# A gated cross-attention block with LoRA on 8 cores: whole weight blocks, another first stage, another last layer

## The chip, the cores and the metric

One Trainium2 chip, eight cores. Each core computes one of the eight batch entries on its own; all read their own copy of the same weights. The time is the device time of the slowest core in microseconds.

## The reference

```python
# setup: x, ctx 8 x 128 x 512, all float32; H = 32 heads of DH = 128; D = 512
def _L0_xattn_ref(hidden_states, key_value_states, attention_mask, position_bias, ln_weight, w_q, w_k, w_v, w_out):
    x = _rmsnorm(hidden_states, ln_weight)
    h_q = (x @ w_q.T).reshape(b, lq, H, DH)
    h_k = (key_value_states @ w_k.T).reshape(b, lk, H, DH)
    h_v = (key_value_states @ w_v.T).reshape(b, lk, H, DH)
    score = jnp.einsum('bqhd,bkhd->bhqk', h_q, h_k) + position_bias[None]
    score = jax.nn.softmax(jnp.where(m, score, -jnp.inf), axis=-1)
    score = jnp.where(m, score, 0.0)
    attn = jnp.einsum('bhqk,bkhd->bqhd', score, h_v).reshape(b, lq, H * DH)
    return hidden_states + attn @ w_out.T

def _L0_ffn_ref(x, lora_A, lora_B, W, bias, lora_weights):
    h = jnp.einsum('bsd,nrd->nbsr', x, lora_A)                    # 8 adapters of rank 16
    coef = (SCALE * lora_weights)[:, None, None]
    lora_out = jnp.einsum('nbsr,nor->bso', h, lora_B * coef)
    return jnp.einsum('bsd,od->bso', x, W) + bias + lora_out

x = x + jnp.tanh(g_xattn[0]) * _L0_xattn_ref(_layernorm(x), ctx_4096, mask, ...)
x = x + jnp.tanh(g_ffn[0]) * _L0_ffn_ref(_layernorm(x), ...)
```

A core thus projects 128 tokens through 32 heads of keys, queries, values and output, 512 features each way, and then one 512 x 512 layer with a low-rank part.

## The kernel before

The weights come in 32 blocks of 1 MB: four kinds (k, q, v, o) for each of G = 8 groups of four heads. A block lies in one of `STAGES = 5` buffers of `stage`. Float32 products are made of the faster fp32r kind: ScalarE rounds the block to `w_hi` (L564), VectorE subtracts to get `w_lo` (L729), and TensorE multiplies hi by hi, lo by hi and hi by lo (L333): twelve products of 512 columns a block. `w_hi` and `w_lo` are rings of four blocks. The first ten blocks (`CHUNKED`) are loaded, rounded, split and used in chunks of 256 KB, and of the first 17 (`SHARED`) GpSimd splits one chunk of four (L263).

Each engine works through an order written out by hand. TensorE's is at L456 to L557, ScalarE's at L623 to L708, VectorE's at L779 to L895, SyncE's loads follow `STREAM`. A group runs `keys`, `turn_keys` (a transpose so that features lie on partitions), `queries`, `turn_queries`, `score`, softmax on VectorE and ScalarE, `turn_probs`, `attend`, `values`, `out_project`; group g's parts are spread over iterations g to g + 2 (L476 to L485). `score` and `attend` multiply in plain float32. SyncE loads a block into a buffer once its former block is split (L208).

At the start, x is normalised (L785 to L799), with the norm weights spread over the partitions by a product (L452). At the end the last output block is multiplied in two banks of 256 columns (`last_out`, L382); x2, its mean, y and the transposes follow, then `weights_on_hi`, `weights_on_lo` and `low_rank` (L521 to L557) for two banks, with LoRA's plain float32 product (L549) between them. Six idle products (`KEEP_WARM`) stand ahead of y's transposes.

Of the kernel before, what the change touches and what calls it, by code (L numbers as in the profile page):

```python
# [14 lines left out]
P = 128  # L32
# [8 lines left out]
WARM_UP = 6  # L41
STAGES = 5
RING = 4
CHUNKED = 10
SHARED = 17
LORA_AFTER = 6
KEEP_WARM = 6


def blocks_used(it):  # L50

    if it == 0:
# [12 lines left out]

def pool_chunk(n):

    return NC - 2 if n < CHUNKED else NC - 1


def his_through(n, chunks=NC):

    return NC * n + chunks if n < CHUNKED else NC * CHUNKED + n - CHUNKED + 1


def splits_through(n, chunks=NC):

    return (NC - 1) * n + chunks - (chunks > pool_chunk(n)) if n < CHUNKED else (NC - 1) * CHUNKED + n - CHUNKED + 1


def landed(n):

    return 16 * (n // STAGES - (CHUNKED - 1 - n % STAGES) // STAGES)


def gated_block(nc, x, ctx_t, mask, g_xattn, g_ffn, bias, ln_w, weights, lora_a, lora_bt, w_t, ffn_bias, lora_w, out):
    stack = ExitStack()
    with stack:
# [9 lines left out]

# [5 lines left out]
        x2_biased = sb("x2_biased", [P, D])  # L104
        result = sb("result", [P, D])
        xn_hi, xn_lo = sb("xn_hi_t", [P, NC, S], FP32R), sb("xn_lo_t", [P, NC, S], FP32R)
        cx_stage = sb("cx_stage_t", [P, NC, S])
        cx_hi, cx_lo = sb("cx_hi_t", [P, NC, S], FP32R), sb("cx_lo_t", [P, NC, S], FP32R)
        stage = sb("stage", [P, STAGES, NC, GF])
        w_hi, w_lo = sb("w_hi", [P, RING, NC, GF], FP32R), sb("w_lo", [P, RING, NC, GF], FP32R)  # L110
        k_tok, q_tok, v_tok = sb("k_tok", [P, GF]), sb("q_tok", [P, GF]), sb("v_tok", [P, GF])
        k_t, q_t = sb("k_t", [P, HG * S]), sb("q_t", [P, HG * S])
# [9 lines left out]
        ln_w_row, ones = sb("ln_w_row", [P, D]), sb("ones", [P, P])  # L122
# [819 lines left out]
```

## Time and profile before

| | |
|---|---|
| median of 3 runs | 152.88 us (152.59 to 153.25) |
| span of the profiled execution, slowest core (7) | 150.4 us |
| spans of all eight cores | 145.6 to 150.4 us |
| busy share PE / DVE / ACT / POOL | 90% / 79% / 71% / 41% |
| DMA | 38.42 MB, mean 255 GB/s over the span |

The profiled execution has no time of its own beside its span; 152.88 - 150.4 = 2.5 us is taken as what lies around a span. A busy PE is a record with modelled ends: products overlap, so the start-to-start distance of two products is what one costs. The shares are means over stages that differ, which is why the windows below are read. Idle time of an engine matters only where somebody waits for it.

### The profile page before, as it was taken

The numbers are of one execution on the slowest core, as the hardware profiler recorded it, in microseconds if no ns is written. First come the engines' busy times: TensorE is split into PE (matmuls) and PEld (weight loads), VectorE is DVE, ScalarE is ACT, GpSimd is POOL, SyncE is SP. The second block draws the span as 40 slices with busy tenths as digits, with TensorE's granted clock in tenths as the row PEclk, the third lists the DMA queues.
The fourth block names the chain that finished last, engine by engine and source line by source line (L and its number), as shares of the span: only waits on it lengthen the run. The fifth ranks groups of instructions, "written<-read, shape, count | busy, mean of one in ns | idle before, by whom it ended". The sixth has DMA issues, their size and how long they took to land.

```text
span 150.4 us, 2080 instructions; the slowest of 8 cores (145.6 to 150.4 us)
## 1 busy us (share of the span) xinstructions
PE 135.4 (90%) x692; PEld 106.3 (71%) x692; DVE 118.1 (79%) x130; ACT 106.7 (71%) x188; POOL 62.0 (41%) x46
## 2 busy tenths in 40 slices
PE   5288999899599999979998899999999997999992
PEld 5155556366287678758885688888878875889892
DVE  1159985539999977895999989969998968995472
ACT  3156777769538987689997894999799849994110
POOL 2006335534604251847995061008000992049630
PEclk9999999999959999999999999999999999999999
DMA  5799998799999999979892999999989999600002
GB/s 87 80 388 245 328 236 243 222 307 348 206 298 406 350 322 301 378 200 370 308 362 81 316 285 331 314 331 342 351 281 324 257 382 325 240 0 4 0 0 70
DMA packets 12252, 38.42 MB, mean 255 GB/s; under 512 B 1873, under 2 KB 2129, under 8 KB 9426
## 3 DMA queue, kind: packets, MB, share of 16 engines
q1 hardware_dynamic: 12240, 38.30, 80.4%
q8 instruction: 5, 0.08, 0.2%
q14 instruction: 5, 0.04, 0.1%
q10 hardware_dynamic: 2, 0.00, 0.0%
HBM read 38.03 MB, written 0.26 MB: 255 GB/s over the span
## 4 chain that ended last, share of the span: by engine, by line
issue 31%; DMA 25%; POOL 17%; PE 15%; SPq 6%; ACT 3%; DVE 2%; POOLq 0%; ACTq 0%; DVEq 0%
DMA stage<-weights_dram 25%; POOL w_lo L270 11%; POOL bias_mask L290 6%; SPq L213 5%; ACT w_hi L572 2%; DVE w_lo L737 1%; PE ps_out L370 1%; PE ps_out L378 1%; PE ps_out L372 1%; PE ps_pv L420 1%; PE ps_pv L425 1%; ACT k_t L582 1%; PE ps_s L410 1%; PE ps_v L347 1%; PE ps_v L346 1%
## 5 line engine op out<-in xcount | busy, mean ns | idle before, releaser
L737 DVE TENSOR_TENSOR w_lo<-stage,w_hi 128x2048 fp32r<-128x2048 f32 (+1 forms) x22 | 53.6, 2448 | 7.8 <-ACT w_hi L575 7.7
L575 ACT CAST w_hi<-stage 128x2048 fp32r<-128x2048 f32 x22 | 41.7, 1911 | 5.2 <-DMA stage<-weights_dram 4.8
L270 POOL TENSOR_TENSOR w_lo<-stage,w_hi 128x512 fp32r<-128x512 f32 x17 | 27.2, 1605 | 38.2 <-ACT w_hi L572 30.6
L726 DVE TENSOR_TENSOR w_lo<-stage,w_hi 128x512 fp32r<-128x512 f32 x30 | 28.5, 985 | 10.0 <-ACT w_hi L572 10.0
L290 POOL TENSOR_TENSOR bias_mask<-bias_stage,mask_add 128x512 f32<-128x512 f32 x8 | 18.5, 2311 | 33.0 <-DMA bias_stage<-bias_dram 33.0
L572 ACT CAST w_hi<-stage 128x512 fp32r<-128x512 f32 x40 | 23.6, 621 | 10.8 <-DMA stage<-weights_dram 10.5
L590 ACT ACTIVATE prob<-scores,neg_max 128x128 f32<-128x128 f32 x32 | 12.5, 392 | 4.2 <-DVE neg_max L750 4.2
L346 PE MATMUL ps_k<-w_hi,cx_hi_t 128*128 128x512 f32 x32 | 14.8, 463 | 0.2 <-ACT w_hi L572 0.2
L346 PE MATMUL ps_q<-w_hi,xn_hi_t 128*128 128x512 f32 x32 | 13.9, 435 | 0.7 <-ACT w_hi L572 0.6
L346 PE MATMUL ps_v<-w_hi,cx_hi_t 128*128 128x512 f32 x32 | 13.2, 414 | 0.0
L347 PE MATMUL ps_k<-w_hi,cx_lo_t 128*128 128x512 f32 x32 | 12.9, 402 | 0.0
L347 PE MATMUL ps_q<-w_hi,xn_lo_t 128*128 128x512 f32 x32 | 12.6, 394 | 0.0
L347 PE MATMUL ps_v<-w_hi,cx_lo_t 128*128 128x512 f32 x32 | 12.6, 393 | 0.0
L370 PE MATMUL ps_out<-w_hi,at_hi_t 128*128 128x512 f32 x28 | 11.5, 411 | 0.3 <-DVE at_lo_t L776 0.3
L355 PE MATMUL ps_q<-w_lo,xn_hi_t 128*128 128x512 f32 x32 | 9.7, 406 | 1.8 <-DVE w_lo L726 1.6
L372 PE MATMUL ps_out<-w_hi,at_lo_t 128*128 128x512 f32 x28 | 10.9, 390 | 0.0
L355 PE MATMUL ps_k<-w_lo,cx_hi_t 128*128 128x512 f32 x32 | 9.9, 408 | 0.5 <-DVE w_lo L726 0.3
L355 PE MATMUL ps_v<-w_lo,cx_hi_t 128*128 128x512 f32 x32 | 9.5, 404 | 0.7 <-POOL w_lo L270 0.7
L410 PEld LDWEIGHTS ps_s<-k_t,q_t 128*128 128x128 f32 x64 | 8.5, 197 | 1.2 <-ACT q_t L582 0.3
L420 PEld LDWEIGHTS ps_pv<-prob_t,v_tok 128*128 128x128 f32 x64 | 8.5, 198 | 0.9 <-ACT prob_t L582 0.4
L410 PE MATMUL ps_s<-k_t,q_t 128*128 128x128 f32 x64 | 9.1, 286 | 0.0
L355 PEld LDWEIGHTS ps_q<-w_lo,xn_hi_t 128*128 128x128 f32 x32 | 5.8, 188 | 4.5 <-DVE w_lo L726 3.4
(140 smaller groups left out, 243.9 us busy)
## 6 DMA issues: line engine op xcount, KB each, us to landing
stage<-weights_dram SPq DMA_DIRECT2D x22, 1024.0 KB, 11.6
stage<-weights_dram SPq DMA_DIRECT2D x40, 256.0 KB, 12.0
bias_stage<-bias_dram SPq DMA_DIRECT2D x8, 256.0 KB, 11.9
wf<-w_t_dram SPq DMA_DIRECT2D x4, 256.0 KB, 16.1
cx_stage_t<-ctx_t_dram SPq DMA_DIRECT2D x1, 256.0 KB, 3.3
x_tok<-x_dram SPq DMA_DIRECT2D x1, 256.0 KB, 7.5
lora_b_sb<-lora_bt_dram SPq DMA_DIRECT2D x1, 256.0 KB, 11.2
lora_a_t<-lora_a_dram SPq DMA_DIRECT2D x1, 256.0 KB, 11.9
```

Of the source, the lines that this page charges most:

```text
L270: g_.tensor_tensor(out=w_lo[:, n % RING, c, :], in0=stage[:, n % STAGES, c, :], in1=as_f32(w_hi[:, n % RING, c, :]), op=ALU.subtract).then ...
L290: g_.tensor_tensor(out=bias_mask[:, g % 2, :, :], in0=bias_stage[:, g % 2, :, :], in1=mask_add[:, :].unsqueeze(1).to_broadcast([P, HG, S]) ...
L346: t.matmul(bank[:, :], l_hi[:, c, :], w_hi[:, n % RING, c, :], start=c == 0, stop=False)
L347: t.matmul(bank[:, :], l_lo[:, c, :], w_hi[:, n % RING, c, :], start=False, stop=False)
L355: last = t.matmul(bank[:, :], l_hi[:, c, :], w_lo[:, n % RING, c, :], start=False, stop=c == pool_last[-1])
L370: t.matmul(ps_out[:, :], at_hi[:, g % 2, head(j)], w_hi[:, n % RING, j, :], start=g == 0 and j == 0, stop=False)
L410: last = t.matmul(ps_s[:, head(j)], q_t[:, head(j)], k_t[:, head(j)], start=True, stop=True)
L572: a.copy(w_hi[:, n % RING, c, :], stage[:, n % STAGES, c, :]).then_inc(block_hi, 1)
L575: a.copy(w_hi[:, n % RING, :, :], stage[:, n % STAGES, :, :]).then_inc(block_hi, 1)
L590: last = a.activation(prob[:, j, :], scores[:, j, :], ACT.Exp, bias=neg_max[:, j:j + 1], scale=1.0, accum_out=row_sum[:, j:j + 1])
L726: v.tensor_tensor(w_lo[:, n % RING, c, :], stage[:, n % STAGES, c, :], as_f32(w_hi[:, n % RING, c, :]), ALU.subtract).then_inc(block_split, 1)
L737: v.tensor_tensor(w_lo[:, n % RING, own, :], stage[:, n % STAGES, own, :], as_f32(w_hi[:, n % RING, own, :]), ALU.subtract).then_inc(block ...
```

## The change

- All blocks are loaded whole, in eight buffers. W of the last layer is the 33rd block. The order begins k0, k1, v0, q0, q1.
- The blocks k0, q0 and q1 aren't split: `turned` multiplies them in plain float32, weights as the stationary side, 16 products of 128 columns, so that the result is transposed already. Splits are of whole blocks, halves for the first four and near the end. GpSimd splits no weights but half of W and rounds half of one block.
- Norm weights, LoRA's weights and the gates come by four small loads on ScalarE's queue and one small product; the norm weights are applied after x's transposes. `k_t` and `q_t` have two buffers.
- At the end, half of o6 moves behind attend(7) and into the two banks. Bank 1 has two extra columns, the sums of the weights' rows (`accum_out` of the rounding), which give the mean of x2 with it. Bank 1 ends first, its y is turned while bank 0 is finished; the features of chunks 2 and 3, then LoRA's product, then the features of chunks 0 and 1.

```diff
-CHUNKED = 10
-SHARED = 17
+STAGES = 8
+HALVED = 4
+STREAM = [("k", 0), ("k", 1), ("v", 0), ("q", 0), ("q", 1)]
+for _it in range(2, G):
+    STREAM += [("k", _it), ("q", _it), ("v", _it - 1), ("o", _it - 2)]
+STREAM += [("v", G - 1), ("o", G - 2), ("o", G - 1)]
+BLOCKS = STREAM + [("f", 0)]
+def is_split(block):
+    return block not in (("k", 0), ("q", 0), ("q", 1))
+PARTS = [2 if m < HALVED or len(SPLIT) - 5 < m < len(SPLIT) - 1 else 1 for m in range(len(SPLIT))]
...
             # SyncE
-                if n < CHUNKED:
-                    for c in range(NC):
-                        sp.dma_start(stage[:, n % STAGES, c, :], weights[n, :, c, :]).then_inc(first_in[n][c], 16)
+                sp.dma_start(stage[:, n % STAGES, :, :], source).then_inc(stage_in[n % STAGES], 16)
...
             # GpSimd
-            for n in range(1, PLACE["q", 1]):
-                share(n)
+            g_.tensor_copy(w_hi[:, m % RING, 0:2, :GF], stage[:, n % STAGES, 0:2, :]).then_inc(rest_hi, 1)
...
             # TensorE
+            def turned(kind, g, bank, tokens, chunks=range(NC)):
+                n = PLACE[kind, g]
+                wait_block(pe, n)
+                for c in chunks:
+                    for j in range(HG):
+                        last = t.matmul(bank[:, head(j)], stage[:, n % STAGES, c, head(j)], tokens[:, c, :],
+                                        start=c == 0 and j == 0, stop=c == NC - 1, skip_group_check=True)
...
-            keys(0)
-            values(0)
-            pe.wait_ge(xn_split, 1)
-            queries(0)
+            pe.wait_ge(cx_split, 1)
+            warm(WARM_UP)
+            turned("k", 0, ps_k, cx_t)
+            pe.wait_ge(rows_in, 64)
+            t.matmul(ps_rows, rows[:, :], spread[:, :], start=True, stop=True).then_inc(rows_spread, 1)
+            pe.wait_ge(xs_done, 1)
+            turn(xs_tok, ps_x, x_turned)
+            keys(1)
+            values(0, (0, 1))
+            pe.wait_ge(xn_ready, 1)
+            turned("q", 0, ps_q, xn_t)
+            turn_keys(1)
+            turned("q", 1, ps_out, xn_t, range(1))
+            score(0)
+            turned("q", 1, ps_out, xn_t, range(1, NC))
+            values(0, (2,))
+            keys(2, (0,))
+            score(1)
...
-            for i in range(2):
-                last_out(i).then_inc(block_used, 1)
-            warm(KEEP_WARM)
+            out_rest(1, True, False)
+            out_last(1, False, True).then_inc(last_done, 1)
+            out_last(0, True, False)
+            pe.wait_ge(y_done, 1)
+            turn_y(1)
+            out_rest(0, False, True).then_inc(last_done, 1)
+            features(xn_hi, w_hi, (2, 3), first=True)
+            features(xn_hi, w_lo, (2, 3), (0,))
+            turn_y(0)
+            features(xn_hi, w_lo, (2, 3), (1,))
+            features(xn_lo, w_hi, (2, 3))
+            low((2, 3))
+            low((0, 1)).then_inc(low_done, 1)
+            features(xn_hi, w_hi, (0, 1))
...
             # ScalarE
+            act.dma_start(rows[0:NC, :], ln_w.rearrange("(c p) -> c p", c=NC)).then_inc(rows_in, 16)
+            act.dma_start(spread[NC + 1:NC + 2, NC + 2:NC + 3], g_ffn.unsqueeze(0)).then_inc(rows_in, 16)
+            hi_of_last((0, 1))
             exps(G - 1)
             attended_hi(G - 2)
-            hi_block(PLACE["o", G - 1])
+            hi_of_last((2, 3))
```

TensorE's queue at the start, before (ps_pv is the idle products, ps_k, ps_v, ps_q the projections; `w_hi`, `w_lo` the split weights, `cx` the context, `xs_tok` the scaled x):

```order
L425 MATMUL ps_pv<-ident 128x128 x6
L452 MATMUL ps_q<-ln_w_row,ones 128x512
L346 MATMUL ps_k<-w_hi,cx_hi_t 128x512
L347 MATMUL ps_k<-w_hi,cx_lo_t 128x512
...
L355 MATMUL ps_k<-w_lo,cx_hi_t 128x512 x4
L346 MATMUL ps_v<-w_hi,cx_hi_t 128x512
L347 MATMUL ps_v<-w_hi,cx_lo_t 128x512
...
L361 MATMUL ps_s<-ident,xs_tok 128x128 x4
...
L355 MATMUL ps_v<-w_lo,cx_hi_t 128x512 x4
...
L355 MATMUL ps_q<-w_lo,xn_hi_t 128x512 x4
L361 MATMUL ps_turn<-ident,k_tok 128x128 x4
```

and now:

```order
L461 MATMUL ps_pv<-ident 128x128 x8
L311 MATMUL ps_k<-cx_t,stage 128x128 x16
L472 MATMUL ps_v<-spread,rows 128x7
L318 MATMUL ps_s<-ident,xs_tok 128x128 x4
L327 MATMUL ps_turn<-w_hi,cx_hi_t 128x512
...
L327 MATMUL ps_v<-w_hi,cx_hi_t 128x512
...
L311 MATMUL ps_q<-xn_t,stage 128x128 x16
L318 MATMUL ps_k<-ident,k_tok 128x128 x4
L311 MATMUL ps_out<-xn_t,stage 128x128 x4
L447 MATMUL ps_s<-k_t,q_t 128x128 x4
L311 MATMUL ps_out<-xn_t,stage 128x128 x12
L333 MATMUL ps_v<-w_lo,cx_hi_t 128x512 x4
```

k0 and q0 are 16 short products straight from `stage`, x's transposes come ahead of k1 and v0, and v0's low part comes after q1.

SyncE's queue at the start, before (`stage` is the weights' buffer):

```order
L204 DMA cx_stage_t<-ctx_t_dram 128x512
L213 DMA stage<-weights_dram 128x512 x2
L215 DMA x_tok<-x_dram 128x512
L213 DMA stage<-weights_dram 128x512 x10
L225 DMA mask_u<-mask_dram 128x128
L213 DMA stage<-weights_dram 128x512 x8
L202 DMA bias_stage<-bias_dram 128x512
L227 DMA gate_in<-g_xattn_dram 128x1
```

and now:

```order
L189 DMA cx_t<-ctx_t_dram 128x512
L200 DMA stage<-weights_dram 128x2048
L202 DMA x_tok<-x_dram 128x512
L200 DMA stage<-weights_dram 128x2048 x3
L204 DMA mask_u<-mask_dram 128x128
L200 DMA stage<-weights_dram 128x2048
L187 DMA bias_stage<-bias_dram 128x512
L200 DMA stage<-weights_dram 128x2048
L187 DMA bias_stage<-bias_dram 128x512
```

A 128x512 load of weights is a chunk, a 128x2048 one a block. x stands behind the whole of k0, and the gates are gone from this queue.

TensorE's queue from the last attend on, before (ps_k and ps_v the banks of the output, ps_s and ps_turn those of the last layer, ps_out LoRA's):

```order
L389 MATMUL ps_k<-w_hi,at_hi_t 128x256
L390 MATMUL ps_k<-w_lo,at_hi_t 128x256
...
L393 MATMUL ps_k<-w_hi,at_lo_t 128x256 x4
L389 MATMUL ps_v<-w_hi,at_hi_t 128x256
...
L393 MATMUL ps_v<-w_hi,at_lo_t 128x256 x4
L425 MATMUL ps_pv<-ident 128x128 x6
L516 MATMUL ps_q<-ident,y_tok 128x128 x2
L516 MATMUL ps_pt<-ident,y_tok 128x128 x2
L526 MATMUL ps_s<-wf_hi,xn_hi_t 128x256
...
L534 MATMUL ps_s<-wf_hi,xn_lo_t 128x256 x4
L549 MATMUL ps_out<-z_t,lora_a_t 128x128 x4
L526 MATMUL ps_turn<-wf_hi,xn_hi_t 128x256
```

and now:

```order
L423 MATMUL ps_v<-w_hi,at_hi_t 128x258 x4
L427 MATMUL ps_v<-w_lo,at_hi_t 128x258 x4
L431 MATMUL ps_v<-w_hi,at_lo_t 128x258 x4
L423 MATMUL ps_k<-w_hi,at_hi_t 128x256 x4
...
L529 MATMUL ps_pt<-ident,y_tok 128x128 x2
L409 MATMUL ps_k<-w_hi,at_hi_t 128x256
...
L547 MATMUL ps_s<-w_hi,xn_hi_t 128x256 x2
L547 MATMUL ps_turn<-w_hi,xn_hi_t 128x256 x2
L547 MATMUL ps_s<-w_lo,xn_hi_t 128x256 x2
L529 MATMUL ps_q<-ident,y_tok 128x128 x2
...
L552 MATMUL ps_out<-xn_t,lora_a_t 128x128 x4
L547 MATMUL ps_s<-w_hi,xn_hi_t 128x256 x2
```

The banks end in the other order and one behind the other, transposes stand between them, and LoRA's product (ps_out) comes ahead of half of the features. The idle products are gone.

## Rows read from the trace of the kernel before

**Rows 1.** Windows, core 7: length, busy us (instructions) by engine, clock, DMA share, GB/s.
```profile
core 7: us, PE busy (x) PEld busy (x) DVE busy (x) ACT busy (x) POOL busy (x), PEclk, DMA share, GB/s
...
0.00:8.00 8.00, 2.94 (x13) 2.67 (x13) 1.18 (x2) 1.90 (x2) 0.93 (x8) 1.00 0.64 99
...
8.00:10.00 2.00, 2.00 (x3) 0.92 (x4) 1.06 (x2) 1.24 (x2) 0.00 (x0) 1.00 1.05 403
...
8.00:45.00 37.00, 33.54 (x132) 21.48 (x133) 28.98 (x42) 24.82 (x51) 14.59 (x11) 0.96 0.96 281
...
40.00:45.00 5.00, 4.32 (x20) 3.60 (x21) 4.85 (x9) 1.10 (x3) 0.08 (x1) 0.69 0.92 284
...
45.00:125.00 80.00, 76.59 (x400) 62.49 (x399) 70.67 (x58) 66.93 (x106) 37.21 (x19) 1.00 0.94 314
...
8.00:130.00 122.00, 114.96 (x559) 87.93 (x560) 104.27 (x104) 96.75 (x167) 51.79 (x30) 0.99 0.94 305
```

**Rows 2.** SyncE's issues of weights: timeline from 0 to 30, and by tile.
```profile
2.57 6.82 SPq L213 DMA_DIRECT2D stage<-weights_dram  x10
...
18.48 6.70 SPq L213 DMA_DIRECT2D stage<-weights_dram  x8
...
L217 SPq DMA_DIRECT2D stage<-weights_dram x22: 327/328/1187, 39.1 to 115.0; - x22
```

**Rows 3.** PE's timeline: start us, us, line, op, out<-in, idle before.
```profile
18.88 0.50 PE L346 MATMUL ps_q<-w_hi,xn_hi_t 128*128 128x512 f32 x1
...
19.53 0.50 PE L346 MATMUL ps_q<-w_hi,xn_hi_t 128*128 128x512 f32 x1
...
52.26 0.33 PE L361 MATMUL ps_pt<-ident,prob_n 128*128 128x128 f32 x1 [0.37 <-DVE prob_n L760]
...
68.26 0.27 PE L361 MATMUL ps_pt<-ident,prob_n 128*128 128x128 f32 x1
...
84.09 0.33 PE L361 MATMUL ps_pt<-ident,prob_n 128*128 128x128 f32 x1 [0.51 <-DVE prob_n L760]
...
98.24 0.27 PE L361 MATMUL ps_pt<-ident,prob_n 128*128 128x128 f32 x1
```

**Rows 4.** PE's waits: line, releaser, us in total, times, longest.
```profile
PE ps_q L355 <- DVE w_lo L726: 1.6, 2, 1.2
...
PE ps_turn L361 <- ACT k_t L582: 1.2, 1, 1.2
...
PE ps_v L355 <- POOL w_lo L270: 0.7, 2, 0.5
```

**Rows 5.** The chain that ended last, from 130 us: start us, us, what.
```profile
133.78 0.44 PE ps_pt L361 x4
...
135.60 0.89 PE ps_pv L420 x8
...
136.49 0.23 PE ps_out L370
...
137.99 0.12 PE ps_k L390
...
140.75 1.34 PE ps_pv L425 x12
...
147.79 0.48 DVE result L894
```

**Rows 6.** Groups by line and form: busy us, mean ns, idle before.
```profile
L575 ACT CAST w_hi<-stage 128x2048 fp32r<-128x2048 f32 x22 | 41.7, 1911 | 5.2 <-DMA stage<-weights_dram 4.8 <-PE ps_k L355 0.4
...
L737 DVE TENSOR_TENSOR w_lo<-stage,w_hi 128x2048 fp32r<-128x2048 f32 x15 | 38.0, 2548 | 5.3 <-ACT w_hi L575 5.3
...
L276 POOL TENSOR_TENSOR norm_out<-norm_in,neg_half 128x2 f32<-128x2 f32 x1 | 1.2, 1174 | 0.0
```

**Rows 7.** DVE's timeline, the statistics of x.
```profile
9.62 0.69 DVE L786 BATCH_NORM_STATS2 bn<-x_tok 128x6 f32<-128x512 f32 x1
...
11.15 0.15 DVE L791 TENSOR_SCALAR norm_in<-var_share 128x1 f32<-128x1 f32 x1
```

**Rows 8.** DMA issues by line: size, us to landing.
```profile
gate_in<-g_ffn_dram SPq DMA_DIRECT2D x1, 0.5 KB, 13.2
```

More of the change, by code:

```diff
@@ new lines, in out_project, with out_rest @@
+                return last
+            cols_in = (halves[0], slice(D // 2, D + 2))
+            bank_last = [ps_last[i][:, :cols_in[i].stop - cols_in[i].start] for i in range(2)]
+            def out_rest(i, start, stop):
+                g, m = G - 2, NTH["o", G - 2]
+                pe.wait_ge(part_hi, parts_through(m))
+                pe.wait_ge(part_split, parts_through(m))
+                pe.wait_ge(sum_split, 1)
+                pe.wait_ge(at_split, g + 1)
+                for j in (2, 3):
+                    t.matmul(bank_last[i], at_hi[:, g % 2, head(j)], w_hi[:, m % RING, j, cols_in[i]],
+                             start=start and j == 2, stop=False)
+                    t.matmul(bank_last[i], at_hi[:, g % 2, head(j)], w_lo[:, m % RING, j, cols_in[i]],
+                             start=False, stop=False)
+                    last = t.matmul(bank_last[i], at_lo[:, g % 2, head(j)], w_hi[:, m % RING, j, cols_in[i]],
+                                    start=False, stop=stop and j == 3)
+                return last
@@ new lines, in _, with features, low @@
+            mf = NTH["f", 0]
+            bank_f = [ps_f[i][:, :D // 2] for i in range(2)]
+            def features(l_parts, w_part, chunks, banks=(0, 1), first=False):
+                for i in banks:
+                    for c in chunks:
+                        t.matmul(bank_f[i], l_parts[:, c, :], w_part[:, mf % RING, c, halves[i]],
+                                 start=first and c == chunks[0], stop=False)
+            def low(chunks):
+                for c in chunks:
+                    last = t.matmul(ps_low[:, :S], lora_a_t[:, c, :], z_t[:, c, :], start=c == 2, stop=c == 1)
+                return last
@@ L577, in copy_out, with hi @@
[L577 to L582 removed]
+            def hi(kind, g, part=None):
+                m, n = NTH[kind, g], PLACE[kind, g]
+                parts = range(PARTS[m]) if part is None else (part,)
+                if m >= RING and parts[0] == 0:
+                    act.wait_ge(block_used, USED[SPLIT[m - RING]])
+                for h in parts:
+                    own = slice(h * NC // PARTS[m], (h + 1) * NC // PARTS[m])
+                    wait_block(act, n)
+                    a.copy(w_hi[:, m % RING, own, :GF], stage[:, n % STAGES, own, :]).then_inc(part_hi, 1)
```

773 lines of the change are left out of this document (392 added, 381 removed).

## The prediction

> **What bounds the kernel now.** I read the page first: PE is busy for 90% of the span and no other engine over 79%, so PE is the engine whose idle time counts. The windows say where it lies [rows 1]: from 45 to 125 us PE is busy 76.6 of 80 us, from 8 to 45 us only 33.5 of 37, though there the record also counts the tails of slow products. Beside it, the 16 DMA engines are 94% busy in both stretches, and yet move 281 GB/s in the early one and 314 in the later. So two things run side by side, almost equally full: PE and the stream of weights.
>
> The chain of waits gives the spacing of PE's work [rows 5]: a 512-column product every 0.23 us, so a block of twelve costs 12 x 0.23 = 2.77; four fp32 heads (score or attend, two records each) 0.89; four transposes 0.44; a 256-column product 0.12. A group in the steady loop is 4 blocks, 2 x 0.89 and 3 x 0.44 (sharing some overlap): 11.1 + 1.8 + 1.3 = 14.2. The timeline agrees: turn_probs starts at 52.26, 68.26, 84.09 and 98.24 [rows 3], so one group took 16.0, the next 15.8, the third 14.15. Two groups lose 3.5 us, the steady one nothing.
>
> What is done by 52.70 (turn_probs(1) ends at 52.26 + 0.44)? Nine blocks (24.9), seven transposes of four (3.1), three fp32 groups (2.7): 30.7 us of work, begun at 9.05. That is 43.6 us for 30.7: 13 us are lost before the loop, the largest item of the kernel. The table of waits names few of them [rows 4]: most is lost in small steps behind chunks that arrive and are cast one by one. The hi products of q0 start a pair 0.65 us apart (18.88, 19.53 [rows 3]) where two cost 0.46. For the last stage, let T be the end of attend(7), 136.49 [rows 5]; from there to the end are 150.4 - 136.5 = 13.9 us.
>
> **Why chunks arrive late.** SyncE issues 256 KB chunks, ten in 6.82 us and later eight in 6.70 [rows 2]: 0.84 us for 0.262 MB is 312 GB/s at most, whatever the memory can give. A whole 1 MB block costs 0.33 us to issue. Whole blocks therefore lift the issue limit, and eight stages keep the queue full when DVE is late. From rows 1: 314 GB/s at share 0.94 is 334 at share 1.
>
> **The change, part by part**, against the profiled run's own 150.4 us span; the median of the runs is 152.88, so 2.5 us lie around the span.
>
> *Start.* Bytes by 8.0 us: 99 x 8 = 0.79 MB; then 403 GB/s [rows 1]. Context and k0 are 1.31 MB: 8 + 0.52/0.403 = 9.3. x behind them: 9.9. Beyond, at 334 GB/s, a block each 3.1 us and a bias 0.8: k1 13, v0 16, q0 19, q1 22, k2 26, q2 30, v1 33, o0 36.5. k0 needs no split any more: 16 fp32 products at 0.89/4 = 0.22 are 3.6 us instead of 2.77 + 0.44 of transposing; times three (k0, q0, q1) that costs PE 1.2 us. It takes 3 casts of 1.91 from ACT and 3 splits from DVE [rows 6], and POOL's share of w_lo goes. The eight warm-up products, now behind cx_split, end near 10, so k0 ends near 13.7. x's statistics take 11.30 - 9.62 = 1.7 [rows 7], POOL's power 1.17 [rows 6], two DVE passes 1.1 (as a 512-column DVE pass is about a quarter of 2.55, and here reads one tensor): xs at 9.9 + 4.0 = 14. Then PE: x turned 14.5, k1 17.3 (cast in halves of 1.0 from 13), v0's six-eighths (8 products, 1.85) 19.5 for q0, which landed at 19; q0 23.1; k1 turned and a quarter of q1 24.4; score(0) 25.3; the rest of q1 28.0; v0's low part 28.9; k2 and score(1) and turn_probs(0) 33.0; q2 with attend(0) 36.7; k2 turned, v1 39.9, o0 42.7, turn_probs(1) 43.1. ACT and DVE pass this list with 0.5 to 2 us in hand at k2 and q2, and o0 arrives 36.5, is cast by 39. I allow 1.4 us for misses: 44.5. One wait is new: rows_in, for the four tiny loads on ACT's queue (norm weights, LoRA's weights, two gates). Behind it stand PE's turn of x, all of k1, and ACT's tanh with v0's cast. Issued by about 3.5, they cost nothing if they land by 14; a gate load that now stands behind blocks on SyncE's queue takes 13.2 [rows 8], by which they come at 16.7 and cost 2.7. I take nothing, as only ACT's own loads stand on their queue. Gain 52.7 - 44.5 = 8.2. Bounds: 9.6 if nothing slips; 3 if PE stalls again for half of what it does now at every new block.
>
> *Loop to T.* 136.49 - 52.70 = 83.8 now. Of it go the 3.5 us above (POOL shares of w_lo end, [rows 4] 0.7 for v, the rest late splits) and the 1.2 behind k_t, which is a late transfer. 79.1 remain; the waits for prob_n and at_lo stay, 0.9: 80.0. ACT is busy 66.9 of 80 us from 45 to 125 [rows 1], so 11.8 of 14.2. DVE is the thinner cover: it now does all of each split also in the early groups, 4 x 2.55 [rows 6] and some 3.0 of softmax and at_lo, 13.2 of 14.2, as in the steady groups of before, where it kept up. If that cover goes, a group is as long as DVE's work and 1 us more a group is 4 us. T = 44.5 + 80.0 = 124.5. Two score buffers (k_t, q_t) hide 0 here, as their waits are not in rows 4.
>
> *Is the stream there?* ACT's casts of o7's first two chunks now stand before exps(7): o7 must land at T - 7 (two chunk casts 1.3, exps 1.7, at_hi 0.6, two casts 1.3, two copies 1.1, attend 0.9; a chunk's cast is estimated above the quarter of 1.91, for its sum). Up to o7 36.7 MB move (32 blocks of 1.049, eight biases, x, context, two of LoRA at 0.262): 8 + 35.9/0.332 = 116.1, against 117.5 needed. It is just in time, 1.4 us of cover; below 328 GB/s each us of delay is a us of time.
>
> *Tail.* After T: out_rest 0.72 covers at_hi (0.6 on ACT); out_last(1) ends T+2.2, and the mean comes with it from two extra columns, so y's second half is ready at T+3.4 while PE does out_last(0) until T+3.7. Turn, out_rest(0) T+4.8, the first half's y T+5.4; half the features, LoRA's fp32 products (0.89) from T+6.7 to T+7.6, low_hi and low_lo under the features of chunks 0 and 1: bank 0 at T+9.0, bank 1 T+9.8. Before: 147.75 - 136.49 = 11.3. The final add and store stay (2.6): end = T + 12.4, gain 1.5. What is removed is 1.34 of warm-up products [rows 5] and the 1.0 of DVE between banks and y; POOL's 3 us split of two f chunks starts at T and is needed at T+5.3. Bounds: 3 gained, 1 lost if ACT's six small steps queue up.
>
> *Clock.* The clock stood at half for part of 40 to 45 (mean 0.69), right after PE had idled 1.2 us for w_lo [rows 1, 4]. 1.5 us were lost. I keep 1.5 in the sum, since each core's span differs by up to 5 us and the slowest counts. By the Trainium skill's page "TensorE: Matmul & The Clock Gate" (Why this matters for your kernels), idle gaps between bursts are what drops the clock, so with fewer gaps the 1.5 would not be paid; by it the sum would be 139.4.
>
> Sum: 124.5 + 12.4 + 1.5 = 138.4 of span, + 2.5 = 140.9, say 141.
>
> **Rivals.** (1) *The stream is the bound.* For it: the DMA engines are already 94% busy, and eight cores ask at once. If the rate stays at the 305 GB/s of 8 to 130 us [rows 1], o7 lands at 8 + 35.9/0.305 = 125.7, T = 132.7, end 145.1, time 147.6. Against: 403 GB/s at 8 to 10 us, when all is queued. 0.14. The Trainium skill's "HBM Reference" (Specifications (TRN2)) puts a core's share at about 358 GB/s with both cores of a pair active; by it o7 would land at 8 + 35.9/0.358 = 108.3 and never bind. No window of rows 1 sits at that figure. (2) *Slower.* The same mechanism further on: with 8 MB queued on every core the rate falls towards the early 281 of rows 1. The point from which it decides is 152.9 - 2.5 - 12.4 - 7 = 131.0 for o7, or 35.9/123 = 292 GB/s; at 281 o7 lands at 135.8 and the time is 157.7. Against: that 281 was with 2 KB rows per packet and issue at 312. 0.04. (3) *The early gain is half*, as ACT and DVE meet each new block late or the four tiny loads for gates and columns hold the x transposes: turn_probs(1) at 48.5, time 145. 0.17. (4) *All of it works*, no slip and no clock loss: 43.1 + 79.1 + 12.4 + 2.5 = 137.1. 0.08. (5) *It does not do what it says*: PE meets another wait for all it saves, within 0.5% of 152.9: 0.02.
>
> **Numbers.** Forecast 0.55, its own range 138.5 to 143.5. The whole range 137 to 148 takes in rivals 1 and 3 and the lower bound of 4. A measurement of this kernel tells 0.5% from nothing. Faster 0.93, same 0.03, slower 0.04.
>
> **What would show it.** Right: turn_probs(1) begins by 45 (it is 52.26); turn_probs repeats every 14.2; DMA moves 320 or more GB/s from 8 to 45 us; PE waits for no w_lo over 0.5 us in the loop; last output product 9.8 after attend(7). Wrong: ACT waiting for DMA at every block after 60 us (rival 1), the transposes of x waiting for a load (rival 3), rates below 300.

## The result, and the profile after

The changed kernel takes 153.81 us (median of 21 executions, 153.33 to 154.27); the kernel before took 152.88 in the same runs (21 executions, 151.34 to 160.96). The ratio is 1.008, with an interval of 1.004 to 1.012: the change makes the kernel 0.8% slower. 141.0 was predicted, with a range of 137 to 148. In the ratios of the experiments below, the rare slow executions of a kernel are left out on both sides; the text counts them.

The spans of the cores show what happened. First the changed kernel, profiled execution: span and mean granted clock of TensorE by core.

```profile
core 0: 138.0 us, clock 0.998
core 1: 136.0 us, clock 1.000
core 2: 137.1 us, clock 1.000
core 3: 137.1 us, clock 1.000
core 4: 138.0 us, clock 0.998
core 5: 136.1 us, clock 1.000
core 6: 151.1 us, clock 0.828
core 7: 150.9 us, clock 0.830
```

Six cores end where the prediction has them (138.4 with its 1.5 us for the clock, 136.9 without). Two neighbours, 6 and 7, end 13 us later at a lower clock, and the slowest core is the time. This isn't one unlucky execution: in each of the 21, at least one of the four pairs of neighbours (0 and 1, 2 and 3, ...) has a mean clock of 0.83 and a span near 151, and in three of them all four pairs have. Over all executions these are 58 pairs of 84. A pair is either at 0.83 or at 0.98 and more.

When does the clock fall? Windows of core 6, which fell, then of core 0, which did not: length, busy us (instructions) by engine, granted clock, DMA share, GB/s.

```profile
core 6: us, PE busy (x) PEld busy (x) DVE busy (x) ACT busy (x) POOL busy (x), PEclk, DMA share, GB/s
12.00:14.00 2.00, 2.00 (x19) 1.86 (x18) 1.59 (x3) 1.99 (x3) 0.00 (x0) 1.00 0.88 287
14.00:16.00 2.00, 2.00 (x10) 1.69 (x9) 2.00 (x4) 0.98 (x3) 0.00 (x0) 0.81 1.04 352
45.00:125.00 80.00, 80.00 (x376) 69.34 (x375) 62.21 (x50) 63.08 (x97) 12.81 (x9) 0.81 0.91 301
...
core 0: us, PE busy (x) PEld busy (x) DVE busy (x) ACT busy (x) POOL busy (x), PEclk, DMA share, GB/s
14.00:16.00 2.00, 2.00 (x12) 1.72 (x12) 2.00 (x3) 1.15 (x3) 0.00 (x0) 1.00 1.01 336
8.00:45.00 37.00, 35.77 (x222) 31.50 (x222) 26.46 (x35) 23.11 (x42) 4.87 (x5) 1.00 1.00 338
45.00:125.00 80.00, 79.49 (x429) 66.63 (x428) 70.08 (x60) 71.12 (x122) 16.99 (x14) 1.00 0.90 303
8.00:100.00 92.00, 90.26 (x509) 76.78 (x509) 73.41 (x71) 71.37 (x114) 14.23 (x12) 1.00 1.00 336
```

On core 6 the clock falls to 0.81 of full speed at 14 us and stays there to the end. That is neither of the two levels, 1.2 and 2.4 GHz, but one between them (0.81 of 2.4 is about 1.95 GHz). TensorE is busy in all 80 us from 45 to 125 and gets through 376 matmul records, where core 0 gets through 429. The DMA engines move about as much on both (301 and 303 GB/s). [Rows 1] have no window at 0.81.

What stands before the fall is k0: sixteen plain float32 products of real weights, dense, right behind the eight idle products. In these microseconds the clock also opens, that is, it goes from its lower level to the full one. The timelines of k0 on core 6 and on core 0 (start, us, engine, line, records; two records a product):

```profile
8.93 4.39 PE L311 MATMUL ps_k<-cx_t,stage 128*128 128x128 f32 x32
...
9.03 4.84 PE L311 MATMUL ps_k<-cx_t,stage 128*128 128x128 f32 x32
```

Sixteen such products take 3.74 us when the clock is open for all of them, 0.23 each; at the lower level one costs 0.43. So some three of core 6's sixteen, and five or six of core 0's, still ran at the lower level. The column PEclk doesn't show this: it prints 1.00 until the first change that the trace has recorded, as in this window of e5 (below), in which eleven records in 2.4 us are 0.43 a product:

```profile
9.60:12.00 2.40, 2.40 (x11) 2.40 (x12) 1.51 (x6) 0.00 (x0) 0.04 (x1) 1.00 1.01 316
```

At the start the pace of the products tells the level, then. By the recorded changes, the clock opens at 10.3 on core 6 and at 9.6 on core 7, at 8.6 on core 2, and at 11.0 to 11.6 on the other five; it falls at 14.0 on core 6 and 13.8 on core 7.

The chain of waits prices the 0.81 clock. Core 6, pieces in order of time (start, us, what); it answers to [rows 5]:

```profile
5.38 3.76 PE ps_pv L461 x16
9.14 4.18 PE ps_k L311 x32
...
49.11 1.05 PE ps_k L333 x4
50.16 1.06 PE ps_pv L456 x8
...
65.43 1.05 PE ps_k L333 x4
...
81.75 1.05 PE ps_k L333 x4
...
136.53 1.06 PE ps_pv L456 x8
...
148.28 0.48 DVE x_tok L952
```

Four 512-column products take 1.05 us, 0.26 each instead of 0.23, and attend 1.06 instead of 0.89. The same point of a group comes at 49.11, 65.43 and 81.75: a group is 16.3 us, where before it was 14.15 at its steadiest [rows 3]. TensorE, the only engine at its limit, now needs 13% more time for the same 512-column products, and it waits for next to nothing: the page gives it 95% of the chain.

On core 0 the same chain, for the points that the prediction names:

```profile
44.44 0.44 PE ps_pt L318 x4
...
58.88 0.48 PE ps_pt L318 x4
...
74.00 0.44 PE ps_pt L318 x4
...
88.31 0.44 PE ps_pt L318 x4
...
124.49 0.89 PE ps_pv L456 x8
...
135.07 0.13 PE ps_turn L583
135.22 0.48 DVE x_tok L952
```

turn_probs(1) begins at 44.4 (52.26 before [rows 3]), attend(7) ends at 125.38 (136.49 [rows 5]), the last add begins 9.84 later (11.30 before [rows 5]). So the work was saved as forecast, 10 us and more, and the clock took 13 back. Against core 0, core 6 is 12.2 late at the end of attend(7) (137.59) and 13.1 at the end.

### The profile page after: what moved, and what is told of

Read it like the earlier page. It is cut to its first block, busy times and chain, and to the rows that moved or that the text cites. A ratio compares the mean times of both kernels' runs of the same rounds, so it can differ in the third digit from the quotient of the medians.

```text
span 151.1 us, 2070 instructions; the slowest of 8 cores (136.0 to 151.1 us)
## 1 busy us (share of the span) xinstructions
PE 142.9 (95%) x738; PEld 127.3 (84%) x738; DVE 105.4 (70%) x113; ACT 100.5 (67%) x173; POOL 29.0 (19%) x33
## 4 chain that ended last, share of the span: by engine, by line
PE 95%; ACT 1%; DVE 1%; POOL 1%; issue 0%; ACTq 0%; POOLq 0%
PE ps_s L447 6%; PE ps_pv L456 6%; PE ps_v L333 6%; PE ps_v L327 6%; PE ps_v L328 6%; PE ps_out L387 5%; PE ps_out L389 5%; PE ps_out L392 5%; PE ps_k L327 4%; PE ps_turn L318 4%; PE ps_q L328 4%; PE ps_q L333 4%; PE ps_k L328 4%; PE ps_q L327 4%; PE ps_k L333 4%; PE ps_out L311 3%
## 5 line engine op out<-in xcount | busy, mean ns | idle before, releaser
L793 DVE TENSOR_TENSOR w_lo<-stage,w_hi 128x2048 fp32r<-128x2048 f32 (+1 forms) x33 | 62.2, 1912 | 7.9 <-ACT w_hi L599 7.7
L599 ACT CAST w_hi<-stage 128x2048 fp32r<-128x2048 f32 (+1 forms) x32 | 51.5, 1641 | 10.3 <-DMA stage<-weights_dram 10.3
L251 POOL TENSOR_TENSOR bias_mask<-bias_stage,mask_add 128x512 f32<-128x512 f32 x8 | 10.2, 1280 | 89.0 <-DVE scores L817 69.9
L817 DVE TENSOR_TENSOR scores<-ps_s,bias_mask 128x512 f32<-128x512 f32 x8 | 5.5, 691 | 18.1 <-PE ps_s L447 18.1
L328 PE MATMUL ps_v<-w_hi,cx_lo_t 128*128 128x512 f32 x32 | 13.9, 433 | 0.0
L387 PE MATMUL ps_out<-w_hi,at_hi_t 128*128 128x512 f32 x26 | 11.6, 445 | 0.0
L327 PE MATMUL ps_k<-w_hi,cx_hi_t 128*128 128x512 f32 x24 | 11.0, 458 | 0.0
L456 PE MATMUL ps_pv<-prob_t,v_tok 128*128 128x128 f32 x64 | 9.9, 307 | 0.0
L659 ACT COPY prob_t<-ps_pt 128x512 f32<-128x512 f32 x8 | 4.7, 589 | 6.9 <-PE ps_pt L318 6.9
L461 PE MATMUL ps_pv<-ident 128*128 128x128 f32 x16 | 3.8, 429 | 5.4 <-DVE cx_lo_t L838 5.4
L392 PE MATMUL ps_out<-w_lo,at_hi_t 128*128 128x512 f32 x26 | 8.2, 433 | 0.0
L333 PEld LDWEIGHTS ps_v<-w_lo,cx_hi_t 128*128 128x128 f32 x32 | 6.9, 220 | 1.3
## 6 DMA issues: line engine op xcount, KB each, us to landing
ffn_bias_b<-ffn_bias_dram SPq DMA_DIRECT2D x1, 256.0 KB, 16.3
```

The costliest lines, as they stand in the source:

```text
L251: g_.tensor_tensor(out=bias_mask[:, g % 2, :, :], in0=bias_stage[:, g % 2, :, :], in1=mask_add[:, :].unsqueeze(1).to_broadcast([P, HG, S]) ...
L327: t.matmul(bank[:, :], l_hi[:, c, :], w_hi[:, m % RING, c, :GF], start=c == 0, stop=False)
L328: t.matmul(bank[:, :], l_lo[:, c, :], w_hi[:, m % RING, c, :GF], start=False, stop=False)
L333: last = t.matmul(bank[:, :], l_hi[:, c, :], w_lo[:, m % RING, c, :GF], start=False, stop=c == NC - 1)
L387: t.matmul(ps_out[:, :], at_hi[:, g % 2, head(j)], w_hi[:, m % RING, j, :GF], start=g == 0 and j == 0, stop=False)
L392: last = t.matmul(ps_out[:, :], at_hi[:, g % 2, head(j)], w_lo[:, m % RING, j, :GF], start=False, stop=g == G - 2 and j == 1)
```

## The experiments

Theory A: the 0.81 clock is set by k0's plain products on real data at the start. Theory B: it is the density of TensorE's whole work, which the change raised. The ratios below are to the kernel before, run beside each experiment on the same chip. Its own median was between 153.4 and 156.2 us, so ratios compare better than microseconds. Four chips were used: 15 for e1 to e4, 11 for e5 to e8, 10 for e9 to e12, 6 for e13 to e17. "Down" is said of a pair whose clock has fallen below full for a large part of the span. The edits are against the changed kernel where nothing else is said.

**Take the cause away, then take its place away.**

```diff
 # e1_ident_k0: only for k0; e2_ident_all: for k0, q0 and q1
-    last = t.matmul(bank[:, head(j)], stage[:, n % STAGES, c, head(j)], tokens[:, c, :], ...)
+    last = t.matmul(bank[:, head(j)], ident[:, :], ident[:, :], ...)
```

> Leaves out k0's product: its 16 plain fp32 products stand in the same place and number, but multiply the identity by itself. In the changed kernel a pair of cores goes to clock 0.81 at about 14 us, after k0's products. Theory A (the plain fp32 products of random data at the start set off the limit): no core falls at 14 us; either none falls (span 136 to 138, time about 141) or pairs fall at 20 to 28 us, in q0 and q1. Theory B (a start without idle time does it, whatever the data): as before, 0.83 in most pairs, time 153 to 154. Theory C (later density does it): the fall comes later, mean clock 0.85 to 0.95.

> Leaves out the products of k0, q0 and q1: all 48 plain fp32 products multiply the identity by itself, same place and number. Theory A: all cores at clock 1.00, time 140 to 142. Theory B: 0.83 in most pairs, 153 to 154. Theory C: the fall is later than 30 us, time between 141 and 153.

e1: 141.71 us (141.2 to 142.48, 4 executions), ratio 0.910 (0.901 to 0.918). e2: 141.92 (141.75 to 142.51, 4 executions), ratio 0.913 (0.906 to 0.920). No core in any execution is near 0.83. The same number of products of the same kind stands in the same place, on the identity, and the kernel takes 12 us less. And q0's and q1's products on real data, plain too and on the open clock, but ten microseconds later (q0's begin at 19.8 us on core 0 of e1), cost nothing.

```diff
 # e3_split_k0: k0 from split weights, 48 fp32r products of 128 columns
-            turned("k", 0, ps_k, cx_t)
+            pe.wait_ge(k0_hi, 1)
+            ... w_hi by cx_hi and cx_lo, then w_lo by cx_hi, as in project, 128 columns each
 # e7_split_warm: the same, with idle products in the wait
+            warm(12)
             pe.wait_ge(k0_hi, 1)
```

> k0 is multiplied from split weights (48 fp32r products of 128 columns) instead of 16 plain fp32 ones; q0 and q1 stay plain. Costs ACT a cast and DVE a split at the start, 1 to 3 us. Theory A with only k0 guilty: no fall at 14 us, time 141 to 144. If the fall moves to q0 (20 to 24 us), plain fp32 products are guilty wherever they stand, time 152 to 155. Theory B: fall at 14 us, time 153 to 156.

> k0 from split weights in 48 fp32r products as in e3_split_k0, and 12 more idle products in the wait for its rounding. e3 had no 0.81 but fell to 0.5 for ten microseconds on five cores behind that wait. If the wait caused the 0.5, it is gone: spans 139.5 to 141, time 142 to 144 us (ratio 0.91 to 0.93). If the 0.5 has another cause, as e3: 147 us, 0.945.

e3: 147.25 us (146.61 to 147.64, and one at 160.6 with a pair at 0.81 and its neighbour at 0.89), ratio 0.945 (0.936 to 0.954), more than the 141 to 144 expected. There is no 0.81 in the profile, but the two microseconds of waiting for the rounding of k0 leave TensorE on the lower level: a 128-column product every 0.21 us where e7 has one every 0.11. The timeline of e3 on core 0, then of e7:

```profile
11.16 0.44 PE L476 MATMUL ps_k<-cx_hi_t,w_hi 128*128 128x128 f32 x1 [2.02 <-issue]
11.40 0.41 PE L476 MATMUL ps_k<-cx_lo_t,w_hi 128*128 128x128 f32 x1
...
18.02 3.62 PE L481 MATMUL ps_k<-cx_hi_t,w_lo 128*128 128x128 f32 x16
...
5.39 6.55 PE L462 MATMUL ps_pv<-ident 128*128 128x128 f32 x40 [5.39 <-DVE cx_lo_t L856]
...
16.12 2.00 PE L482 MATMUL ps_k<-cx_hi_t,w_lo 128*128 128x128 f32 x16 [0.66 <-DVE w_lo L869]
```

e7: 142.37 us (141.89 to 146.2, 4 executions), ratio 0.918 (0.911 to 0.924): the wait had caused it. k0 isn't needed in plain float32 for the gain.

```diff
 # e4_pause: TensorE waits for q1's block before k1
+            wait_block(pe, PLACE["q", 1])
             keys(1)
```

> PE waits for the landing of q1 (about 22 us) before k1, so it idles some 7 us after k0 and the rest is as in the changed kernel. Theory A: the fall at 14 us stays (k0 is before the pause), or is let go in the pause and comes back in q0; 0.83 in most pairs, time 157 to 161. Theory B: no fall at the start; if nothing falls later either, span 144 and time about 147.

e4: five executions at 163.7 to 165.3, 2.7 us and more above the 157 to 161 of theory A, and one at 148.83 with no pair down. The windows of core 2, which fell:

```profile
14.00:16.00 2.00, 0.25 (x3) 0.00 (x0) 2.00 (x4) 0.58 (x3) 0.00 (x0) 0.81 1.03 344
...
18.00:24.00 6.00, 1.13 (x3) 0.94 (x4) 3.32 (x7) 0.92 (x2) 0.78 (x2) 0.50 1.00 323
...
28.00:125.00 97.00, 97.00 (x478) 85.18 (x477) 69.59 (x56) 72.31 (x113) 12.53 (x9) 0.81 0.96 310
```

0.81 is there at 14 us as before; in the pause the clock drops to its lower level, and when it rises again (at 27 us) it rises to 0.81, not to 1. So the fall has happened before k1 and nothing later is needed for it (against theory B), and ten microseconds at the lower level did not lift it here.

**Put the cause into the kernel before.**

```diff
 # e9_before_plain, against the kernel before
-            warm(WARM_UP)
+            pe.wait_ge(cx_split, 1)
+            warm(8)
+            for _ in range(4):
+                for c in range(NC):
+                    t.matmul(ps_pv[:, :P], cx_stage[:, c, :], cx_stage[:, c, :], start=True, stop=True)
```

> The kernel before, with the suspected cause put in: its six idle products wait for the split context and become eight, and sixteen plain float32 products of the context with itself (unused) follow, as dense as k0's in the changed kernel. Theory A (plain products on real data while the clock opens set 0.81): some cores run at 0.81 from about 14 us on, spans 158 to 162, ratio 1.05 to 1.09. Rival C (the limit belongs to the changed kernel's density as a whole): no 0.81; keys(0) begins 3 us later but on an open clock, ratio 1.00 to 1.01.

e9: 161.67 us (161.13 to 163.3, 4 executions), ratio 1.053 (1.047 to 1.058). Span and clock by core:

```profile
core 0: 149.8 us, clock 1.000
...
core 2: 159.1 us, clock 0.826
core 3: 156.1 us, clock 0.828
core 4: 159.3 us, clock 0.829
core 5: 155.8 us, clock 0.829
```

Sixteen products that nobody uses bring the 0.81 clock in four executions of four to a kernel that exceeded 160 us in two of 43 beside these runs. The edit also lets the idle products, eight instead of six, wait for the split context; that part alone wasn't tried, but e1 has the same eight in the same place, and no fall. So sixteen such products are enough in this kernel too, and it needn't be weights: the context with itself does it.

**When and how much.** These five kernels differ from the changed one only in what stands ahead of k0's sixteen products, or when.

```diff
-WARM_UP = 8
+WARM_UP = 0        # e5_no_warm
+WARM_UP = 26       # e6_warm_long; e15_warm_22: 22; e11_warm_18: 18; these three also:
-            pe.wait_ge(cx_split, 1)
             warm(WARM_UP)
+            pe.wait_ge(cx_split, 1)
 # e13_late_start, WARM_UP = 8
+            wait_block(pe, 2)
             pe.wait_ge(cx_split, 1)
```

> The idle products ahead of k0's sixteen plain float32 products are left out, so these start with TensorE's clock still at its lower level. Theory A (the 0.81 clock is set by k0's plain products on real weights when they run just as the clock has opened): most of the sixteen now run at the lower clock, no core falls to 0.81. They take 11 to 12 of them at 0.41 us and the rest at 0.22 instead of all near 0.3, so the start is 1.5 to 2 us later than in the changed kernel on its full-clock cores: span 139 to 141, time 142 to 144 us, ratio 0.91 to 0.93. Rival A' (any plain block at the start trips it, wherever the clock stands): 0.81 again from about 15 us on some cores, 153 to 166 us.

> 26 idle products from the moment the identity is there (about 1.8 us) instead of 8 from 5.5 us: the clock opens during the idle products, some 3 us before k0's plain ones. Theory A1 (the coincidence of opening and plain products on real weights matters): no 0.81, 140 to 142 us, ratio 0.90 to 0.92, the best correct version. Theory A2 (these products at the full clock so early trip it however long the clock has been open): 0.81 on some cores from 12 to 14 us, 152 to 166 us.

> As e6_warm_long with 18 idle products instead of 26, so that k0's products start when k0 lands (9.1 to 9.6) instead of at 10.8, on a clock that opened at 5 to 8. If the start is on the path: 1.3 us less than e6, 140.5. If PE absorbs it later (e5, whose k0 ends 1.5 us after e6's, was as fast as e6): 141.5 to 142. By theory A it may fall to 0.81 now and then, as one of e6's four times (155.3) suggests, since k0's products come nearer to the opening.

> As e11_warm_18 and e6_warm_long with 22 idle products: k0's plain ones begin about 10.0 us, between e11 (8.4 to 9.2, 0.81 in all six executions) and e6 (10.8, one of four). If what counts is how much of them lies ahead of some 13 us: 0.81 in a part of the executions, 141.7 in the others. If e11 and e6 differed by chance: as e6 or as e11 throughout.

> The changed kernel with TensorE's whole start put off until the third block (v0, at some 16 us) has landed; then the same eight idle products and k0's sixteen plain ones, so that their relation to the opening of the clock is kept and only the time since the kernel's start is later by about 7 us. If the coincidence with the opening matters: 0.81 on some cores from about 20 us, spans 154 to 158, time 157 to 161. If it is the time since the start (0.81 came between 12.7 and 14.0 us in every kernel that had it, however long the clock had been open): no 0.81, spans 143 to 146, time 146 to 149.

The second column says when k0's first product comes, counted from the opening of the clock, over the cores of the profiled execution.

| | k0's first product | chip | executions with a pair at 0.83 | median us, ratio |
|---|---|---|---|---|
| e5, no idle products | 4.4 to 6.0 us before it | 11 | 0 of 4 | 141.63, 0.916 (0.909 to 0.923) |
| e11, 18 | 0.8 to 3.1 us after | 10 | 6 of 6 | 153.54 |
| e15, 22 | 1.9 to 3.0 us after | 6 | 0 of 4 | 140.71, 0.920 (0.917 to 0.923) |
| e6, 26 | 2.8 to 4.3 us after | 11 | 1 of 4 | 141.97, 0.915 (0.909 to 0.922) |
| e13, all 10 us later | 2.0 us before to 0.2 after | 6 | 5 of 6 | 163.76 (148.84 without) |

Timelines of e5 (core 0), e11 (core 4, which fell), e15 (core 6, which did not) and e13 (core 6, which fell), start, us:

```profile
9.59 6.44 PE L311 MATMUL ps_k<-cx_t,stage 128*128 128x128 f32 x32 [9.59 <-DMA stage<-weights_dram]
...
2.09 7.05 PE L461 MATMUL ps_pv<-ident 128*128 128x128 f32 x36 [2.09 <-POOL neg_half L236]
8.98 3.74 PE L311 MATMUL ps_k<-cx_t,stage 128*128 128x128 f32 x32
...
2.09 7.08 PE L461 MATMUL ps_pv<-ident 128*128 128x128 f32 x44 [2.09 <-POOL neg_half L236]
9.00 3.74 PE L311 MATMUL ps_k<-cx_t,stage 128*128 128x128 f32 x32
...
19.64 3.74 PE L311 MATMUL ps_k<-cx_t,stage 128*128 128x128 f32 x32
```

On these two cores of e11 and e15, k0's products start at the same microsecond and take the same 3.74, 0.234 each, so on them neither the time nor the pace tells the two kernels apart. What does is the 36 and 44 idle records in the same 7 us: on core 6 of e15 the clock had opened earlier (6.1 against 7.9 us) and more of the idle products ran on it. Over all cores e15's k0 does start later, at 8.9 to 9.9 us against 8.4 to 9.2, and the two ran on different chips; e13, which fell, shared its chip with e15.

The recorded changes of the clock bear the account out, in the five profiles with a fall (the changed kernel, e4, e9, e11, e13). Take the pairs in which the clock of at least one core opened between 1.2 us ahead of k0's first product and 1.4 us behind it (in e9, of the first added one): seven of thirteen fell. Of the six whose cores both opened outside of this stretch none fell (one pair of e9 has no record for one of its cores). The bounds were drawn after the runs and no run was made to test them. On all fourteen cores that fell, the fall comes 4.1 to 5.2 us after the first of the sixteen products, at 13 to 14 us or at 24. So in these runs sixteen real plain products set 0.81 when they come close to the opening of the clock; with more idle products on the open clock first, or with most of the sixteen ahead of the opening, they mostly didn't. It is the place beside the opening, and not the time since the start: e13 has the same products 10 us later, and falls. The expectation for e11 (now and then) was too mild, e6 fell once, where by its theory A1 it was never to fall, and e15, of which a part was to fall, never did.

```diff
 # e14_half_real: k0's last eight products on the identity
 # e16_two_bursts
-            turned("k", 0, ps_k, cx_t)
+            turned("k", 0, ps_k, cx_t, range(2))
+            warm(6)
+            turned("k", 0, ps_k, cx_t, range(2, NC))
```

> The changed kernel with k0's last eight of sixteen products on the identity (half of k0's product is left out); the first eight are on real weights. If a few of them are enough: 0.81 and 153 us. If their number counts: no 0.81, as with none, 141.7.

> The changed kernel with six idle products between the first eight and the last eight of k0's plain ones. e14 showed that eight real ones at the opening don't set 0.81. If sixteen do so only in one burst: no 0.81 and, with 1.3 us more at the start, 141 to 142 us. If their sum counts, however spread: 0.81 in most executions, 153 to 155.

e14: 140.49 us (140.16 to 141.0, 4 executions), ratio 0.919 (0.915 to 0.922); e16: 142.05 (141.26 to 142.75, 6 executions), ratio 0.913 (0.909 to 0.917). With eight real products at the opening none of four executions has a pair down, and with sixteen that have 1.3 us of idle ones between them none of six. Here the opening lay as close to the first product as in the kernels that fall, on three and on five of the eight cores.

**The prediction's other terms, on an undisturbed clock.**

```diff
 # e8_five_stages, against e1_ident_k0
-STAGES = 8
+STAGES = 5
 # e10_lora_last, against e5_no_warm
-            low((2, 3))
-            low((0, 1)).then_inc(low_done, 1)
             ... features of chunks 0 and 1, both banks
+            low((2, 3))
+            low((0, 1)).then_inc(low_done, 1)
             ... LoRA's second products
```

> The changed kernel with k0's products on the identity (k0's product is left out, as in e1_ident_k0) and five buffers of the weights' stream instead of eight. With the clock full, this sizes the deep queue. Prediction's view (the stream limits until about 100 us and the buffers hold it at 320 GB/s or more): five buffers stall the loads now and then, 143 to 147 us against 141.7 with eight. Rival (the work of TensorE, 95% busy, bounds and the buffers are slack): 141.5 to 142.5 us, no difference.

> e5_no_warm with LoRA's first product behind all the features instead of ahead of half of them. Prediction's view (low_hi and low_lo are hidden under the features of chunks 0 and 1): PE now waits for one ScalarE copy (0.45) and one VectorE subtraction (0.35) with their hand-overs, so 1.0 to 1.4 us more than e5's 141.6: 142.6 to 143.0. Rival (VectorE and ScalarE set the end of the kernel, not this order): under 0.3 us.

e8: 141.84 us (141.22 to 142.07, and 149.28 once), ratio 0.914 (0.907 to 0.921); e1 had 0.910. Three more buffers bring nothing that can be measured: the expectation of 143 to 147 is missed, and the rival holds.

e10: 142.25 us (141.94 to 142.76), ratio 0.928 (0.924 to 0.931), e5's ratio 0.916, on another chip. 142.6 to 143.0 us were expected. Within the trace, core 0, the wait is there (the table of waits, then the timeline):

```profile
PE ps_s L581 <- DVE low_lo_t L946: 0.8, 1, 0.8
...
133.94 1.05 PE L552 MATMUL ps_out<-xn_t,lora_a_t 128*128 128x128 f32 x8
135.33 0.29 DVE L946 TENSOR_TENSOR low_lo_t<-ps_out,low_hi_t 128x128 fp32r<-128x128 f32 x1 [2.52 <-ACT low_hi_t L771]
136.49 0.48 DVE L952 SCALAR_TENSOR_TENSOR x_tok<-ps_s,rstd,xs_tok 128x256 f32<-128x256 f32 x1 [0.87 <-PE ps_s L583]
```

From the end of attend(7) (125.26) the second of the two last adds begins 11.6 later, at 136.90, where it is 9.84 in the changed kernel: 1.8 us on that core, some 1.2% in the ratio. That is more than the whole tail has gained (1.46).

**The version to keep.**

```diff
 # e12_k0_halves, e17_halves_again (the same file), against e5_no_warm: k0 in two loads
+                    sp.dma_start(stage[:, 0, 0:2, :], source[:, 0:2, :]).then_inc(k0_half, 16)
+                    sp.dma_start(stage[:, 0, 2:4, :], source[:, 2:4, :]).then_inc(stage_in[0], 16)
```

> e5_no_warm with k0 loaded in two halves, so that its products start some 1.5 us earlier on the closed clock and end at 14.0 to 14.5 instead of 16.0. No 0.81 expected (12 or so of the 16 still at the lower clock). If the start is on the path: 1.5 us less than e5, 140.1. If the later stages absorb it: 141.3 to 141.6.

> e12_k0_halves once more, on the chip of e16, as the candidate for the kernel to keep. 140.5 to 141.5 us in all executions, ratio 0.915 to 0.925, if k0's products on the closed clock never set 0.81.

e12: 141.0 us (140.48 to 142.12), ratio 0.920 (0.916 to 0.924). e17: 142.53 (five at 141.81 to 143.89), ratio 0.917 (0.911 to 0.922), and one execution at 155.57 with a pair at 0.83: neither the 140.5 to 141.5 nor the freedom from the fall that were expected. k0's products begin at 8.97 instead of 9.59, 0.6 earlier and not 1.5, and the ratio is e5's within its interval. e5, e12, e15 and e16 beat both kernels by about 8%. None is shown to be free of the fall: e17 and e12 are one file, which fell once in 12. But a rare fall isn't theirs alone: over the kernels without the sixteen products in that place a pair was down in four of 60 executions (one each of e3, e6, e8 and e17), and the kernel before was over 160 us in four of 64. With the sixteen products in their place a fall is the rule; whether the rare falls have the same cause isn't shown.

## Why the prediction was wrong

*The clock: the step that failed.* The sum had 1.5 us for it, taken from a loss at the lower level that [rows 1] show. On the pair that fell it cost 13.1 us (151.1 against 138.0 in one profile), and since the slowest core counts and each execution has such a pair, all of it is in the time. The prediction named k0's sixteen plain products and priced them at 3.6 us of TensorE; they take 3.74 where the clock is open for all of them (e11). What it did not ask was what they do to the clock of everything behind them. So the step that failed is the clock term of the sum, and with it the price of k0: 1.5 us stood where 13.1 were paid. e1 takes only their data away and gives 141.71, e9 puts them into the kernel before and gives 5% more. None of the rivals had it; rival 2, the one on the slower side, was about the stream.

The Trainium skill has this third level in "TensorE: Matmul & The Clock Gate" (Seeing it yourself): a limit on peak current that takes the clock of a die to 13/16 once three of its cores run dense matmuls on real data, and holds it while the load lasts. The trace agrees on the level (0.81), on the data (e1 against the changed kernel) and on its holding (e4). It differs on who and when: here pairs of cores fall, often one pair alone with both cores of its neighbour at 1.00. And from 45 to 125 us TensorE is busy for 76.4 to 77.9 of 80 us on all eight cores of the kernel before, and for 77.4 to 79.3 in e1, all of it on real data, at a clock of 1.00 throughout. By that rule as it stands these would be at 0.81 too and the change would gain; the measurement decides, and here the burst beside the opening of the clock mattered, not the long load.

On the six cores at full clock the clock never went back to its lower level between its opening and the last microsecond of the work, so there the 1.5 us weren't paid either.

*The start: right.* Forecast was turn_probs(1) ending at 44.5; on core 0 it ends at 44.88, on a start with a plain k0. The signs hold: turn_probs(1) begins before 45, and DMA moves 338 GB/s from 8 to 45 us, where 320 was asked. The transposes of x begin at 14.1 and wait for no load, so rival 3's small loads cost nothing. In e5, k0's products end at 16.0 instead of 13.9 on core 0 (9.59 + 6.44 against 9.03 + 4.84) and turn_probs(1) begins only 0.4 later (44.66 against 44.28 in the timeline): 1.8 of those 2.2 us are absorbed, so the early part has slack that the list of landing times did not show.

*The loop: right in its sum.* 80.0 forecast, 80.5 on core 0 (44.88 to 125.38). A group was to take 14.2; turn_probs comes after 14.4, 15.1 and 14.3. The table of waits of core 0 has no w_lo. ACT does wait for the stream after 60 us, which the prediction listed as a sign of rival 1:

```profile
ACT w_hi L599 <- DMA stage<-weights_dram: 5.4, 5, 1.9
```

Five waits of 1.9 at most in 65 us, and none of them reaches TensorE: the cover of the ring of `w_hi` was enough. 336 GB/s from 8 to 100 us is the rate that the prediction took from the share (334), and rivals 1 and 2 don't occur. But the weight that it gave to the eight buffers was wrong: five do as well (e8). The whole blocks may be what lifts the rate; that wasn't tried by itself, and the reason given for it doesn't stand in the rows. The 312 GB/s "at most" is the slower of two readings: the first ten chunks go out in 6.82 us [rows 2], which is 384 GB/s. (The DMA share from 8 to 45 us, given as 94%, is 0.96 in [rows 1]; nothing in the sum hangs on it.)

*The tail: right.* T + 9.8 for the last product: it ends at 135.20, T + 9.82. 1.5 us gained forecast, 1.46 measured (11.30 to 9.84); by e10, LoRA's place alone is worth that much.

So the forecast of the work (a span of 136.9 without its clock term, 138.4 with it) fits the six cores at full clock, 136.0 to 138.0, and the time of the slowest core was missed by 12.8.

## To carry over

A stage of dense plain float32 products on real data, here on all eight cores, that begins about when TensorE's clock opens can set the clock of a whole pair of cores to 0.81 for the rest of the kernel. Read the clock and span of every core before any wait; if neighbours stand at 0.83 for all of the span, look at what TensorE did in the microseconds before the fall. Here leaving out the eight idle products, or putting six more between two bursts, turned 0.8% slower into 8% faster: warming up is not free of risk, and its place belongs in the sum.

## What the runs showed of the hardware

- A third granted clock, 0.81, beside full and half. In the profiles it came on both cores of a pair within 0.5 us of each other, 4.1 to 5.2 us after the first of the sixteen products, and was never left before the end of the work but for the lower level in a pause, and back to it (e4).
- It depends on data: real against identity operands, same instructions, 153.8 against 141.7.
- It depends on what precedes: with 18 idle products ahead of k0 a pair fell in six of six executions, with 22 in none of four (on another chip), with k0's products at the same pace and 0.5 us later in the mean.
- At 0.81 a 512-column product costs 13% more (0.26 against 0.23), the four float32 heads of an attend 19% (1.06 against 0.89); the changed kernel, bound by TensorE, becomes 9 to 11% longer (151.1 us against 136.0 to 138.0).
- The column PEclk prints 1.00 ahead of the first recorded change, also where the products run at half pace (e5).
- Open: why pairs fall and not dies; why a later plain block (q0, q1) or the loop does not do it; what makes one pair fall and the next not in the same execution; and whether the rare falls of the other kernels have the same cause.
